# L1 attention: the router's gelu behind the exponentials, the table load behind the query copy, powers between scatters, the adds of combine in front of the update

### Which function is being tuned?

```python
x = L0_attn_hidden_states                                  # (16, 256, 128), 4096 tokens
x = x + 0.5 * _L0_ffn_ref(_layernorm(x), ...)              # 16 experts and a shared one
x = x + _L0_attn_ref(_layernorm(x), ...)
x = x + 0.5 * _L0_ffn_ref(_layernorm(x), ...)
x = x + 0.5 * _L1_ffn_ref(_layernorm(x), ...)              # 8 experts, the top 2 of each token
x = x + _L1_attn_ref(_layernorm(x), ...)                   # the stage that changes
x = x + 0.5 * _L1_ffn_ref(_layernorm(x), ...)              # its router runs inside that stage

def _L1_attn_ref(x, Wq, bq, Wk, bk):
    q = jnp.einsum('bsd,ed->bse', x, Wq) + bq
    k = jnp.einsum('bsd,ed->bse', x, Wk) + bk
    attn = jax.nn.softmax(jnp.einsum('bse,bte->bst', q, k) / np.sqrt(d_model), axis=-1)
    attn = eye[None, :, :] + attn
    attn = attn - jnp.mean(attn, axis=-1, keepdims=True)
    return jnp.einsum('bst,btd->bsd', attn, x)

def _L1_ffn_ref(x, ...):
    h = jax.nn.gelu(xf @ Wr1.T + br1, approximate=False)
    probs = jax.nn.softmax(h @ Wr2.T + br2, axis=-1)
    w, idx = jax.lax.top_k(probs, 2)                       # then the experts, gelu between two products
```

### Which lines change?

- ScalarE: in a step the router's gelu stands right behind the exponentials, then the scaling of `combine`'s second result (`scale_y`), and the copy of the transposed norms for the next projections (`ahead1`) after these. The load of the exponential's table, which a small exponential triggers, goes from behind the gelu to behind the copies of keys and queries.
- TensorE: the router's logits go in front of the projections of keys and queries (`start_a1`).
- VectorE: the first four adds of `combine` go in front of `update`; the softmax weights lose two small instructions (the sum of the row times its reciprocal is taken as 1); norms, the choice of experts and their places become generators whose instructions are put in turns.
- GpSimd: the two powers of a step stand behind the third and the sixth scatter; they stood in front of the first and behind the fourth.

```diff
@@ GpSimd
             def attn1_and_route():
                 power(a1["ve1"], a1["rstd1"], 0, 0)
                 power(a1["ve1"], a1["rstd1"], 1, 1)
-                for n in range(GROUPS + 3):
-                    if 1 <= n < GROUPS - 1:
-                        power(a1["ve1"], a1["rstd1"], n + 1, (n + 1) % 2)
+                power(a1["ve1"], a1["rstd1"], 2, 0)
+                copies = [(j, k) for j in range(TILES) for k in (0, 1)]
+                for n in range(1, GROUPS + 3):
                     if n >= 3:
-                        send_rows(GROUPS + n - 3, (0, 1))
-                    if 1 <= n <= GROUPS:
+                        send_part(GROUPS + n - 3, copies[0:3])
+                    if n <= GROUPS:
                         route_power(GROUPS + n - 1)
                     if n >= 3:
-                        send_rows(GROUPS + n - 3, (2, 3))
+                        send_part(GROUPS + n - 3, copies[3:6])
+                    if n < GROUPS - 2:
+                        power(a1["ve1"], a1["rstd1"], n + 2, n % 2)
+                    if n >= 3:
+                        send_part(GROUPS + n - 3, copies[6:8])
@@ ScalarE, step of attn1
                     A(attn[:, 0, p, :], bank[p][:], ACT.Identity, bias=cst("bq1")).then_inc(a1["qT"], 1)
+                    if n >= 3:
+                        A(warm[:], ones[:, 0:2], ACT.Exp)
                     if second:
                         transposed(n - 1, 1 - p)
...
                     ins.then_inc(a1["e"], 1)
+                    if n >= 2:
+                        route_gelu(GROUPS + n - 2, bank[2 + p])
+                    if n + 2 < GROUPS:
+                        scale_y(0, n + 2)
                     if norm and second:
                         ahead1(n + 1, 1 - p)
-                    if n + 2 < GROUPS:
-                        scale_y(0, n + 2)
-                    if n >= 2:
-                        route_gelu(GROUPS + n - 2, bank[2 + p])
-                        if norm:
-                            A(warm[:], ones[:, 0:2], ACT.Exp)
@@ TensorE, step of attn1
-                    if 1 <= n < GROUPS:
-                        start_a1(n, p)
                     if n >= 3:
                         pe.wait_ge(a1["e"], min(n, GROUPS))
                         if n > GROUPS:
                             pe.wait_ge(m_pos, q - 2)
                         route_logits(q - 1, bank[5 - p])
+                    if 1 <= n < GROUPS:
+                        start_a1(n, p)
@@ VectorE, combine and attn1
+            def combine_steps(u, g):
...
                 for j in range(TILES):
                     T = g * TILES + j
-                    mch.mark(V.scalar_tensor_tensor(X[:, T, :], y[:, j, 0:D], share[:, 0, T:T + 1], X[:, T, :], ALU.mult, ALU.add))
-                mch.need()
+                    last = V.scalar_tensor_tensor(X[:, T, :], y[:, j, 0:D], share[:, 0, T:T + 1], X[:, T, :], ALU.mult, ALU.add)
+                    if j < TILES - 1:
+                        yield
+                last.then_inc(m_y0, 1)
+                yield
+                dve.wait_ge(m_y0, q + 1)
                 dve.wait_ge(m_ys, q + 1)
                 V.tensor_tensor(group_of(g), group_of(g), y[:, :, D:], ALU.add).then_inc(m_x, 1)
+                yield
...
-                    ch.mark(V.tensor_tensor(mx[:, 4 + p, :], rsum[:, p, :], rinv[:, p, :], ALU.mult))
-                    yield
-                    ch.need()
-                    ch.mark(V.tensor_scalar(mx[:, 6 + p, :], mx[:, 4 + p, :], 1.0, 1.0 / SEQ, ALU.add, ALU.mult))
-                    yield
-                    ch.need()
                     for j in range(TILES):
                         cols = slice((j % 2) * SEQ, (j % 2 + 1) * SEQ)
                         last = V.tensor_scalar(work[:, p, 2 + j // 2, cols], work[:, p, j // 2, cols],
-                                               rinv[:, p, j:j + 1], mx[:, 6 + p, j:j + 1], ALU.mult, ALU.subtract)
+                                               rinv[:, p, j:j + 1], 2.0 / SEQ, ALU.mult, ALU.subtract)
...
                 def step(n):
                     p, q = n % 2, GROUPS + n - 2
-                    if n >= 3:
-                        route_choose(q - 1, bank[5 - p])
-                    if 2 <= n < GROUPS + 2:
-                        route_norm(q)
+                    none = lambda: iter(())
+                    norms = layer_norm(n + 1, 1 - p) if 1 <= n < GROUPS - 1 else none()
+                    all_of(in_turns(variance_of(norms, 3),
+                                    choose_steps(q - 1, bank[5 - p]) if n >= 3 else none(),
+                                    norm_steps(q) if 2 <= n < GROUPS + 2 else none()))
                     if n < GROUPS:
-                        one = Chain(dve, s["one"], n * 4)
-                        norms = layer_norm(n + 1, 1 - p) if 1 <= n < GROUPS - 1 else iter(())
-                        some(norms, 3)
+                        one = Chain(dve, s["one"], n * 2)
                         all_of(maximum(one, n, p))
-                        all_of(norms)
-                    if n >= 3:
-                        route_place(q - 1, bank[5 - p])
+                    all_of(in_turns(norms, place_steps(q - 1, bank[5 - p]) if n >= 3 else none()))
                     if n < GROUPS:
                         all_of(weights(one, n, p))
+                    added = combine_steps(0, n + 2) if n + 2 < GROUPS else none()
+                    some(added, 4)
                     if 1 <= n <= GROUPS:
                         update(n - 1, 1 - p)
                         dve.wait_ge(s["two"], n)
-                        route_head(q + 1)
-                    if n + 2 < GROUPS:
-                        combine(0, n + 2)
+                    all_of(in_turns(head_steps(q + 1) if 1 <= n <= GROUPS else none(), added))
```

More of the change, by code:

```diff
@@ L240, in program @@
         m_ids, m_live, m_to = sem("m_row_ids"), sem("m_live_slots"), sem("m_result_rows")
-        m_ys, m_sofar, m_cnt, m_tile, m_below, m_exp, m_share = (sem("m_" + n) for n in ("y_scaled", "so_far", "counts", "tile_list", "below", "exp", "shares"))
+        m_y0, m_ys, m_sofar, m_cnt, m_tile, m_below, m_exp, m_share = (sem("m_" + n) for n in ("first_added", "y_scaled", "so_far", "counts", "tile_list", "below", "exp", "shares"))
         m_w = [sem(f"m_staged{b}") for b in range(STAGES)]
@@ L487, in _, with send_rows, send_part @@
             front0(0, 0, 0, 0)
-            def send_rows(q, tiles):
+            def send_rows(q, tiles=range(TILES)):
+                send_part(q, [(j, k) for j in tiles for k in (0, 1)])
+            def send_part(q, part):
                 to = slot_rows[:].rearrange("a (b c) -> (a b) c", c=ROW)
@@ L492, in send_rows @@
                 pool.wait_ge(m_pos, q + 1)
[L493 to L496, removed]
+                for j, k in part:
+                    nc.gpsimd.indirect_dma_start(to, bass.IndirectOffsetOnAxis(pos[:, q % ROW_RING, j, k:k + 1], 0),
+                                                 row[:, q % ROW_RING, j, :], None).then_inc(m_rows[q % ROW_RING], 16)
             def route_power(q):
@@ L1241, in normed, with normed_steps @@
                 return last
+            def normed_steps(src, p, to, done):
+                for j in range(TILES):
+                    last = V.tensor_scalar(to[:, j:j + 1, 0:D], src(j), mv[:, p, j, 0:1], rstd[:, p, j:j + 1],
+                                           ALU.subtract, ALU.mult)
+                    if j < TILES - 1:
+                        yield
+                last.then_inc(done, 1)
+                yield
             def stats(ch, m, g, p):
@@ L1391, in layer_norm @@
                 dve.wait_ge(a1["rstd1"], n + 1)
-                normed(lambda j: tile_of(n, j), p).then_inc(a1["xn"], 1)
+                yield from normed_steps(lambda j: tile_of(n, j), p, xn[:, p], a1["xn"])
             def some(steps, n):
@@ L1525, in route_head, with head_steps @@
             def route_head(q):
+                all_of(head_steps(q))
+            def head_steps(q):
                 p = 2 + q % 2
@@ L1528, in route_head, with norm_steps @@
                     last = V.bn_stats(st[:, p, j, :], tile_of(q % GROUPS, j))
-                then(last)
+                mch.mark(last)
+                yield
+                mch.need()
                 for j in range(TILES):
                     last = V.bn_aggr(mv[:, p, j, :], st[:, p, j, :])
-                then(last)
+                mch.mark(last)
+                yield
+                mch.need()
                 plus_eps(p).then_inc(m_ve, 1)
+                yield
             def route_norm(q):
+                all_of(norm_steps(q))
+            def norm_steps(q):
                 b = q % ROW_RING
@@ L1540, in route_norm, with choose_steps @@
                     dve.wait_ge(m_T, q - ROW_RING + 1)
-                normed(lambda j: tile_of(q % GROUPS, j), 2 + q % 2, row[:, b]).then_inc(m_xn, 1)
```

(46 more changed lines are left out.)

### Where does the old version spend its time?

One profiled execution on the slowest core, in us unless ns is written; L12 is line 12 of the kernel. 1 busy time (PEld: TensorE's weight loads), 2 busy tenths in 40 slices (PEclk: granted clock), 3 DMA queues, 4 the chain that ended last, 5 costly groups with the idle time before them and its releaser, 6 DMA issues.

```text
span 1204.1 us, 17008 instructions
## 1 busy us (share of the span) xinstructions
PE 1002.4 (83%) x4796; PEld 790.9 (66%) x4796; DVE 822.2 (68%) x2552; ACT 649.0 (54%) x1287; POOL 636.9 (53%) x599
## 2 busy tenths in 40 slices
PE   5999999989889999997664699995578863999980
PEld 3878888767668788885443577774356652777770
DVE  6777777756777777775454476774588844677774
ACT  4656565677645555563110467674466711766763
POOL 2565666633336566664677156565116763556661
PEclk8999999999999999998555799998699955999995
DMA  9960000000000000000112576662301116666637
GB/s 334 413 248 1 0 0 0 1 1 1 1 1 1 1 0 0 0 1 0 37 50 94 199 244 232 243 222 64 101 21 35 44 39 212 207 232 238 232 109 222
DMA packets 44918, 122.79 MB, mean 102 GB/s; under 512 B 8240, under 2 KB 21168, under 8 KB 38960
## 3 DMA queue, kind: packets, MB, share of 16 engines
q1 hardware_dynamic: 34864, 101.24, 23.4%
q0 software_dynamic: 9984, 20.73, 5.5%
HBM read 31.25 MB, written 42.27 MB: 61 GB/s over the span
## 4 chain that ended last, share of the span: by engine, by line
PE 39%; POOL 18%; DVE 13%; issue 13%; DMA 9%; ACT 7%; POOLq 0%; DVEq 0%; SPq 0%; ACTq 0%
PE bank L797 8%; PE bank L798 8%; PE bank L799 8%; DMA y_rows<-ysb,to_row 7%; POOL slot_rows L495 6%; POOL y_rows L515 5%; POOL lo L464 5%; PE bank L803 4%; PE bank L860 2%; DVE lo L1754 2%; PE bank L1043 1%; DMA y_pairs<-y_rows 1%; DVE work L1468 1%; ACT work L670 1%; PE bank L1147 1%
## 5 line engine op out<-in xcount | busy, mean ns | idle before, releaser
L464 POOL TENSOR_TENSOR lo<-work,hi 128x512 fp32r<-128x512 f32 (+1 forms) x176 | 227.3, 1292 | 176.7 <-ACT hi L597 176.6
L515 POOL DMA_INDIRECT y_rows<-ysb,to_row x184 | 186.2, 1012 | 159.0 <-DVE ysb L1723 115.1
L597 ACT ACTIVATE hi<-work 128x512 fp32r<-128x512 f32 (+1 forms) x176 | 111.0, 631 | 101.3 <-DVE work L1419 100.8
L495 POOL DMA_INDIRECT slot_rows<-row,pos x128 | 124.9, 976 | 61.1 <-issue 34.4
L1409 DVE TENSOR_TENSOR work<-work,bank 128x512 f32<-128x512 f32 (+1 forms) x176 | 120.5, 684 | 53.2 <-ACT work L603 46.8
L797 PE MATMUL bank<-xh,w_high 128*128 128x512 f32 (+1 forms) x352 | 142.0, 403 | 2.0 <-ACT work L603 1.3
L1754 DVE TENSOR_TENSOR lo<-work,hi 128x512 fp32r<-128x512 f32 x184 | 126.7, 691 | 21.3 <-ACT hi L672 18.1
L799 PE MATMUL bank<-xh,w_low 128*128 128x512 f32 (+1 forms) x352 | 139.5, 396 | 0.0
L798 PE MATMUL bank<-xl,w_high 128*128 128x512 f32 (+1 forms) x352 | 139.4, 396 | 0.0
L670 ACT ACTIVATE work<-bank,staged 128x512 f32<-128x512 f32 x184 | 129.6, 706 | 8.4 <-PE bank L799 8.1
L1419 DVE TENSOR_TENSOR work<-work,bank 128x512 f32<-128x512 f32 (+1 forms) x176 | 120.4, 684 | 12.8 <-DVE work L1409 2.1
(11 more groups left out here) (223 smaller groups left out, 2319.6 us busy)
## 6 DMA issues: line engine op xcount, KB each, us to landing
staged<-experts SPq DMA_DIRECT2D x46, 1028.0 KB, 5.0
slot_rows<-row SPq DMA_DIRECT2D x1, 19008.0 KB, 51.2
xg<-slot_rows SPq DMA_DIRECT2D x46, 264.0 KB, 4.1
y_pairs<-y_rows SPq DMA_DIRECT2D x16, 512.0 KB, 5.1
experts_raw<-w_all SPq DMA_DIRECT2D x2, 2048.0 KB, 14.0
y_rows<-ysb,to_row POOLq DMA_INDIRECT x184
w_raw<-w_all SPq DMA_DIRECT2D x4, 520.0 KB, 7.0
slot_rows<-row,pos POOLq DMA_INDIRECT x128, 2.3
```

Source lines behind the costliest of these rows:

```text
L464: nc.gpsimd.tensor_tensor(lo[0:M, n, :], work[0:M, 1, n, :], hi[0:M, n, :].bitcast(F32), ALU.subtract).then_inc(s_ul, 1)
L495: nc.gpsimd.indirect_dma_start(to, bass.IndirectOffsetOnAxis(pos[:, q % ROW_RING, j, k:k + 1], 0), row[:, q % ROW_RING, j, :], None).then_ ...
L515: nc.gpsimd.indirect_dma_start(y_rows[:], bass.IndirectOffsetOnAxis(to_row[:, t % 4, b:b + 1], 0), ysb[:, t % 2, b, :], None).then_inc(m_s ...
L597: A(hi[0:M, n, :], work[0:M, 1, n, :], ACT.Copy).then_inc(s_uh, 1)
```

### What were the times without the change?

| | |
|---|---|
| three runs | 1205.34, 1209.75, 1210.65 us, median 1209.75 |
| the profiled execution | 1205.89 us, span 1204.1 us |
| busy | PE 1002.4, DVE 822.2, ACT 649.0, GpSimd 636.9 us |
| mean granted TensorE clock | 0.896 |
| the stage that changes | from about 845 to 1009 us of the span |

### Faster or slower?

Change in run time: -0.77%.

The changed kernel took 1196.88 us (median of nine runs, 1196.27 to 1203.03), the kernel before 1206.97 us in the runs beside it (nine, 1205.34 to 1210.65): a ratio of 0.9923, 95% interval 0.9904 to 0.9942, or 10.1 us by the medians.

What follows compares the result with a forecast made beforehand. VectorE, nearly full, and norms waiting for GpSimd's power were taken to limit each step's gain. Six steps at 0.8 us (4.8) plus about 1 for head and tail took 5.8 off 1209.75, giving 1204 us, range 1198 to 1210.

Steps and rivals of the forecast that it cites:

- the starting value: Whole kernel before the change: taken as 1209.75 us, from which the forecast gain of 5.8 us was subtracted.
- what a step can gain: Full steps of the stage: VectorE nearly full, norms still waiting for GpSimd's power, so 0.5 to 1.2 us gained per step.
- Its sum: Whole stage: six full steps at 0.8 us give 4.8, head and tail about 1 more, 5.8 us in all.
- The place of the loads: ScalarE's two table loads in each step's loop: moved out of its way, scores start at about 923.1, 0.65 us earlier.
- The rival: Router's norm: VectorE halts until GpSimd's power is done, losing 1.5 us in each of six steps; about 1214 us; slower 0.09.
- Head and tail: Start and end of the stage: about 1 us gained together; the scatters behind the last group only shift.

### Why the prediction missed

**The outcome and its main cause.** 5.8 us were forecast, from 1209.75 to 1204 us with a range of 1198 to 1210; the kernel went from 1206.97 to 1196.88 us, 10.1 us. The direction was right, the size was off. Of the 7.1 us between forecast and result 2.8 are the starting value, a median of three executions that nine did not bear out; 4.3 are gain that was not foreseen. The main cause of the gain is ScalarE's order (with TensorE's logits, which follow it): the gelu right behind the exponentials, and the load of the exponential's table behind the query copy. With this order alone put back, and VectorE and GpSimd as in the change, the kernel took 1207.0 us, as much as before (ratio 0.9993, interval 0.9976 to 1.0010), and VectorE waited 6.3 us for the logits and 5.8 us for the scores in five steps, of which the changed kernel shows neither wait. With all of VectorE put back instead it still took 1199.1 us (0.9928, 0.9910 to 0.9945). ScalarE's order needs GpSimd's beside it: with the latter alone put back the kernel took 1203.2 us. No run had ScalarE's and TensorE's order without the rest.

**The step that failed: what a step can gain.** The prediction held that VectorE is nearly full, so that a step of the stage gains no more than 0.5 to 1.2 us, with 0.35 us for the two small instructions and nothing for the turns. Its sum counted six full steps; the trace has four of 14.7 to 15.9 us and one of 13.4 between the router's hidden products. These five gained 11.4 us, 2.3 each (74.5 to 63.1). With all of VectorE put back they took 68.9 us, a gain of 1.1 each: for VectorE's old train of instructions the bound held. What it missed is that the train itself became 1.2 us a step shorter (68.9 to 63.1), where 0.35 had been counted. VectorE was nearly full, but its full was not a fixed amount of work: its busy time fell from 13.0 to 11.3 us a step. With the same instructions one after another instead of in turns, a step took 13.5 us instead of 12.85, so the turns are worth 0.6 us. The two small instructions put back cost 0.5 us a step; part of that are the four instructions behind them, which take a constant in the change (1.27 us in all instead of 1.38 in that run). The place of the adds of `combine` was not tested alone. In the time of the kernel less is left of it, since the head of the stage gave back 3.5 us (38.2 us with VectorE put back, 41.8 with the change): some 2 us by the medians, with intervals that overlap. With VectorE put back the stage was 5.8 us shorter than before in the traces (163.3 against 169.1), which is the forecast's number, and the kernel 8.9 us by the medians (1207.99 to 1199.13); what makes up these 3 us stays open. The Trainium skill, "VectorE: DVE Perf Modes", section "Rules for kernel authors", advises to minimize the number of operations and not the semaphores between them; the first half agrees (two fewer, 0.5 us). The turns change neither number, only what stands between an operation and the one that needs its result, and saved 0.6 us.

**The place of the loads: right, the size too small.** The prediction said that two table loads stand in the loop and that the change takes them out of its way. It gave that 0.65 us at the scores. Measured, the scores start 6.5 us behind the end of the exponentials (917.38 to 923.89) instead of 7.9 (915.90 to 923.76), that is 1.35 us sooner. The two projections and the transposes had been added up as 2.1 and 1.1 us one after the other; in the trace they overlap and take 2.8 us together (921.08 to 923.89). The sooner scores are not what the step follows, though: they end 1.0 us before VectorE takes them up (925.86 and 926.83). A switch of ScalarE's table shows as 1.28 us on the engine in both traces; the next instruction starts 1.29 us behind the start of the load (917.40 to 918.69). The Trainium skill, "ScalarE: Activation LUTs", section "What ACT_TABLE_LOAD costs", gives about 1283 ns for the load, which agrees, and a drain of about 1380 ns beside it, of which neither trace shows anything at that place.

**The table load by itself.** With the load of the exponential's table alone put back behind the gelu the median was 1206.2 us (0.9990, 0.9973 to 1.0006), nearly the whole gain gone. The path was another than the prediction's: the load then stood in front of the scaling as well, VectorE waited 3.1 us in five steps for the scaled y and only 0.6 for the scores. In the kernel before, the scaling came ahead of the loads, so this run prices a load in that place and not the old order; a load behind the scaling, and the gelu's place by itself, were not tried.

**The clock: not in the sum.** The forecast went up to the start of the scores and had no term for their length, 3.58 us in the step that it read. The granted clock was 0.89 in two of five steps before and 1.00 in all five after, and the scores took 2.0 us in each of the five after. In the trace of before VectorE waited 1.3 and 1.4 us for the logits behind slow scores, and 0.2 and 0.3 us behind fast ones (0.9 in the last step, where it has less to do). The two steps at 0.89 were 1.2 us longer than the two full ones at 1.00 (15.9 against 14.7), so an estimate from these rows puts the clock at some 2.4 of the 11.4 us. No run shows it: in the kernel before, one product of about 1.1 us in TensorE's gap ahead of the logits did not keep the clock up (scores of 3.57 us in every second step still, 1204.4 us), so what made it fall there stays open.

With the load put back behind the gelu, TensorE's gap ahead of the projections grew from 0.53 to 2.04 us; one traced execution kept the full clock (five steps 67.4 us), another, 4 us slower, had a clock of 0.89 in two steps (five steps 69.9 us). One product of about 1.1 us in that gap brought the median from 1206.2 to 1201.7 us without altering VectorE's waits. So of the 8 to 9 us that this load costs (by the ratios and by the medians), some 4.2 are length of the loop (67.3 against 63.1 us in five steps) and about 4.5 go when the gap is filled, which points to the clock; the executions of 1206 us and more were not traced, so it is not shown.

**The parts are not a sum.** The new VectorE order without the new ScalarE order makes the five steps no shorter (76.6 us against 74.5 before, most of the difference in one step at a clock of 0.79): VectorE spends what it saved in the waits for logits and scores. ScalarE's, TensorE's and GpSimd's order with the old VectorE gives 68.9 us, all together 63.1.

**The rival: its mechanism is there, and small.** The strongest way to a slower kernel was said to be VectorE standing at the router's norm until GpSimd's power is done, 1.5 us in each of six steps. In the changed kernel VectorE waits 2.6 us in all in five steps for the powers. That it is so little is the work of GpSimd's new order: with it alone put back, VectorE waited 9.1 us in four steps, the later steps took 14.2 to 14.5 us and the kernel 1203.2 us (0.9962, 0.9940 to 0.9984).

**Head and tail: the sign was wrong for the head.** About 1 us was forecast as a gain of head and tail. The tail only shifted, as said (55.7 and 55.6 us). The head, from the first scaled y to the router's first hidden product, became 2.8 us longer (38.9 to 41.8). Of this 1.5 us come from the turns: the norms of the first two groups now alternate, so group 0 waits for group 1's power, and TensorE's first transposes start 10.1 us behind the first scaled y instead of 8.6. The rest lies within what one and the same head shows from execution to execution: with the old norms it took 38.9 us before and 40.6 in the kernel before with the one product, which comes behind the head; with the new ones 40.2 us where the first two scores took 2.00 and 1.89 us (the two small instructions put back) and 41.8 where they took 2.78 and 3.39 (the change).

### What carries over to other kernels?

Before costing a reorder, find which wait ends last in each round of the loop, and then ask which engine is next behind it: here VectorE's wait for the logits, behind a scaling, a load and the gelu on ScalarE, ended the step, and only when it was gone did VectorE's order and GpSimd's order count. Ask also what else stands behind an instruction that is moved: a load put in front of a scaling held up an add that nobody had in mind. An engine that is busy nine tenths of the time can still be shortened without taking work from it, by putting independent instructions between dependent ones. Do not put in turns what has a first consumer waiting: the two first norms paid 1.5 us for it.

### What did the runs show of the hardware?

TensorE's granted clock changed between executions of one and the same kernel with the same order of work: with the table load put back, one trace shows 1.00 in all five steps, the other 0.89 in the first two. In the second step of the latter TensorE did nothing for 2.04 us ahead of the projections, and the first of these took 2.08 us at a clock of 0.50 instead of 1.12; in the former the same gap of 2.04 us was followed by 1.12 us at the full clock.

GpSimd's indirect scatters follow one another at 1.26 us (0.96 each and 0.30 between them), and in a step of 12.9 us of the changed kernel (913.69 to 926.60) eight of them and two powers of 1.04 us leave GpSimd one wait, of 0.6 us, for VectorE: beside VectorE, GpSimd leaves little room in this stage.
